# Queries of the first and fourth cross-attention: two split products per head in place of folded query weights

### What is the reference?

```python
q_hk  = (hidden_q @ Wq.T).reshape(b, s, H, K)            # H = 16 heads, K = 128, hidden width 512
q_big = jnp.einsum('bshk,hkq->bshq', q_hk, w_kc_q)       # 384 per head
q_r   = jnp.einsum('bshq,hqr->bhsr', q_big, W_qr)        # R = 64
k_r   = jnp.einsum('bld,hdr->bhlr', kv_rope, W_kr)       # D_C = 128
scores = jnp.einsum('bhsr,bhlr->bhsl', q_r, k_r)
attn  = softmax(scores)
```

### Which lines change?

`whole` is gone. `head` multiplies Wq of one head with the tokens as a split product (3 x 4 matmuls of 128x512) and `query` multiplies the result with the folded rest of the weights as a second split product (3 matmuls of 128x512). The high part of Wq is made by ScalarE (`weights`) and the low part by GpSimd (`weights_low`). High and low parts of the first product (`qh_hi`, `qh_lo`) and of the rest of the weights (`nn_hi`, `nn_lo`) are made by ScalarE and VectorE from PSUM. Wq is packed transposed on the host. Some buffers move, and semaphores are counted anew; the second cross-attention has only new counts.

```diff
@@ TensorE, folded(st)
-                def whole(i):
-                    w = wx_pair[i % 2]
-                    pe.wait_ge(sem("second_got"), p2 + i + 1)
-                    for j in range(2):
-                        if i:
-                            pe.wait_ge(sem("wf_lo"), c0 + 2 * i + j - 1)
-                        for k in range(KT):
-                            m = pe.matmul(bank[4 + j][:, k * P:(k + 1) * P], w[:, j * 512 + k * P:j * 512 + (k + 1) * P],
-                                          nn[:, j * P:(j + 1) * P], start=True, stop=True)
-                        m.then_inc(sem("wf_ready"), 1)
+                def head(h):
+                    pe.wait_ge(sem("wq_lo"), w0 + h + 1)
+                    if h >= 2:
+                        pe.wait_ge(sem("qk_lo"), h0 + h - 1)
+                    three(bank[4 + h % 2][:, :], [(w[h % 2][:, k * P:(k + 1) * P], a[:, k, :]) for w, a in
+                                                  ((wx_hi, xf_hi), (wx_hi, xf_lo), (wx_lo, xf_hi)) for k in range(KT)]
+                          ).then_inc(sem("first_ready"), 1)
 
                 def query(h):
-                    pe.wait_ge(sem("wf_lo"), c0 + h + 1)
+                    l, i = slice(h % 2 * P, (h % 2 + 1) * P), h // 2 % 2
+                    pe.wait_ge(sem("qk_lo"), h0 + h + 1)
+                    pe.wait_ge(sem("second_got"), n0 + h // 2 + 1)
                     if h >= 2:
                         pe.wait_ge(sem("ql_lo"), h0 + h - 1)
-                    three(bank[6 + h % 2][:, :], [(w[h % 2][:, k * P:(k + 1) * P], a[:, k, :]) for w, a in
-                                                  ((wf_hi, xf_hi), (wf_hi, xf_lo), (wf_lo, xf_hi)) for k in range(KT)]
-                          ).then_inc(sem("ql_ready"), 1)
+                    three(bank[6 + h % 2][:, :], [(nn_hi[i][:, l], qh_hi[h % 2]), (nn_hi[i][:, l], qh_lo[h % 2]),
+                                                  (nn_lo[i][:, l], qh_hi[h % 2])]).then_inc(sem("ql_ready"), 1)
...
                 middle(0)
                 narrow(0)
-                whole(0)
+                pe.wait_ge(sem("second_got"), n0 + 1)
                 norm_transposes(st)
                 pe.wait_ge(sem("xn_lo"), KT * (before(st, "xsplit") + 1))
-                for i in range(H // 2 - 1):
-                    if st == "x0" and i == 1:
+                for h in range(H):
+                    if st == "x0" and h == 2:
                         first_context()
-                    middle(i + 1)
-                    query(2 * i)
-                    narrow(i + 1)
-                    query(2 * i + 1)
-                    whole(i + 1)
+                    head(h)
+                    if h % 2 == 0 and h + 2 < H:
+                        middle(h // 2 + 1)
+                    elif h % 2 and h + 1 < H:
+                        narrow(h // 2 + 1)
+                    if h:
+                        query(h - 1)
                 scores(st, 0)
-                query(H - 2)
+                query(H - 1)
                 scores(st, 1)
-                query(H - 1)
@@ ScalarE, folded(st)
+                def weights(h):
+                    act.wait_ge(sem(f"wx_in{h // 2 % 2}"), 16 * (12 * ci + h // 4 + 1))
+                    if h >= 2:
+                        act.wait_ge(sem("first_ready"), h0 + h - 1)
+                    copy(wx_hi[h % 2], wx_pair[h // 2 % 2][:, h % 2 * 512:(h % 2 + 1) * 512], "wq_hi")
...
+                if xi:
+                    act.wait_ge(sem("x_added"), TT * STAGES.index(st))
+                weights(0)
                 middle(0)
+                weights(1)
                 narrow(0)
-                whole(0)
-                whole(1)
                 tokens_high(st, xf_hi)
...
@@ VectorE, folded(st)
+                narrow(0)
                 tokens_low(st, xf_hi)
+                for h in range(H):
+                    if st == "x0" and h % 2 == 0:
+                        rope(h // 2)
+                    if st == "x0" and h == 2:
+                        first_context()
+                    head(h)
+                    if h % 2 and h + 1 < H:
+                        narrow(h // 2 + 1)
+                    if h:
+                        query_low(st, h - 1)
@@ GpSimd
+            def weights_low(st, h):
+                pool.wait_ge(sem("wq_hi"), before(st, "wqsplit") + h + 1)
+                pool.tensor_tensor(wx_lo[h % 2], wx_pair[h // 2 % 2][:, h % 2 * 512:(h % 2 + 1) * 512],
+                                   wx_hi[h % 2].bitcast(F32), ALU.subtract).then_inc(sem("wq_lo"), 1)
+
             def rope():
+                weights_low("x0", 0)
+                weights_low("x0", 1)
...
                     pool.tensor_tensor(to[:, :, half:DC], of[:, :, 0:half], sin[:, :, half:DC], ALU.mult
                                        ).then_inc(sem("krot_done"), 1)
+                    if b < B - 1:
+                        weights_low("x0", 2 * b + 2)
+                        weights_low("x0", 2 * b + 3)
@@ host
-            parts = [Wq[h * P:(h + 1) * P] for h in hs]
+            parts = [tiles(Wq[h * P:(h + 1) * P].T) for h in hs]
```

More of the change, by code:

```diff
@@ L102, in per_stage @@
                  pre=int(st != "a2"), split=H if c["split"] else 0, xsplit=int(bool(c["split"])),
-                 wsplit=H if c["split"] else 0, csplit=int(bool(c["split"])))
+                 wqsplit=H if c["split"] else 0, wksplit=H if c["split"] else 0, csplit=int(bool(c["split"])))
     elif st in XL:
-        n.update(xsplit=1, wsplit=H * (st == "x1"))
+        n.update(xsplit=1, wqsplit=H, wksplit=H * (st == "x1"), ranks=H if st == "x1" else H // 2,
+                 second=2 * H if st == "x1" else H // 2)
     elif st in ("f0", "f1"):
@@ L286, in program @@
         wx_pair = [wq_pair[:, 0:2432], carve(2432)]
+        qh_hi, qh_lo = [[carve_r(T) for _ in range(2)] for _ in range(2)]
+        nn_hi, nn_lo = [[carve_r(256) for _ in range(2)] for _ in range(2)]
+        mt = wg[:, 0:256]
+        assert at[0] <= probs_at
+        at[0] = probs_at
         xf_hi = carve_r(KT * T).rearrange("p (k t) -> p k t", k=KT)
[L288 to L291, removed]
+        wx_hi, wx_lo = [[carve_r(512) for _ in range(2)] for _ in range(2)]
+        assert at[0] <= probs_at + 4 * LK
         xf_lo = xnT_r[:, :].rearrange("p (k t) -> p k t", k=KT)
@@ L418, in _, with query_weights @@
             sp.dma_start(const[:, :], io["const"][:, 0:NRESIDENT]).then_inc(sem("const_in"), 16)
-            def query_weights(st, h0):
+            def query_weights(st):
                 pack = io["q_" + st]
@@ L425, in load @@
                     if i >= 2:
-                        sp.wait_ge(sem("wf_ready"), h0 + 2 * i - 2)
+                        sp.wait_ge(sem("wq_lo"), before(st, "wqsplit") + 2 * i - 2)
+                        sp.wait_ge(sem("second_ready"), before(st, "second") + i - 1)
                     sp.dma_start(wx_pair[i % 2], pack[i]).then_inc(sem(f"wx_in{i % 2}"), 16)
@@ L435, in opening_context @@
             def opening_context():
-                load = query_weights("x0", 0)
+                load = query_weights("x0")
                 load(0)
@@ L457, in opening_context @@
                     sp.dma_start(io["kvf"][b], raw[b % 3]).then_inc(sem("kvf_out"), 16)
-                sp.wait_ge(sem("wf_ready"), H - 2)
+                sp.wait_ge(sem("wq_lo"), H - 2)
+                sp.wait_ge(sem("second_ready"), H // 2 - 1)
                 for h in range(4):
@@ L492, in latent_xattn @@
                     if st == "x3":
-                        load = query_weights(st, h0)
+                        load = query_weights(st)
                         load(0)
@@ L504, in latent_xattn @@
                             load(i)
-                        sp.wait_ge(sem("wf_ready"), h0 + H - 2)
+                        sp.wait_ge(sem("wq_lo"), before(st, "wqsplit") + H - 2)
+                        sp.wait_ge(sem("second_ready"), before(st, "second") + H // 2 - 1)
                     else:
                         for h in range(2, H):
-                            sp.wait_ge(sem("wk_lo"), H + h - 1)
-                            sp.wait_ge(sem("wf_ready"), h0 + h - 1)
+                            sp.wait_ge(sem("wk_lo"), before(st, "wksplit") + h - 1)
+                            sp.wait_ge(sem("wf_ready"), before(st, "ranks") + h - 1)
                             sp.dma_start(w1_head[h % 2], io["q_x1"][h]).then_inc(sem(f"wx_in{h % 2}"), 16)
-                        sp.wait_ge(sem("wk_lo"), H + H)
-                        sp.wait_ge(sem("wf_ready"), h0 + H)
+                        sp.wait_ge(sem("wk_lo"), before(st, "wksplit") + H)
+                        sp.wait_ge(sem("wf_ready"), before(st, "ranks") + H)
                     for h in range(4):
@@ L536, in load_q @@
                     if "q" in c["split_terms"] and not first:
-                        sp.wait_ge(sem("wq_lo"), before(st, "wsplit") + i)
+                        sp.wait_ge(sem("wq_lo"), before(st, "wqsplit") + i)
                     elif c["qr"]:
```

(125 more changed lines are left out.)

### What does the profiler show before the change?

The page is one execution under the profiler, slowest core; times in us unless marked ns, Lnnn a source line. Parts: engine busy times, 40 slices in busy tenths (PEclk is TensorE's granted clock), DMA queues, the critical chain, the costliest instruction groups (busy, mean ns, idle before and its releaser), DMA issues. The chain is left out here.

```text
span 2852.8 us, 37993 instructions
## 1 busy us (share of the span) xinstructions
PE 2575.1 (90%) x13632; PEld 2018.6 (71%) x13647; DVE 1538.7 (54%) x2739; ACT 1108.9 (39%) x1927; POOL 882.4 (31%) x606
## 2 busy tenths in 40 slices
PE   8999989997989999996999667799759999979996
PEld 6899857886866699975777444455428899858872
DVE  5677633334236677724444674533562777435556
ACT  2576513333323366642333332111103666523332
POOL 2455402222437655511222492000000455203320
PEclk9999989998999999998999788899879999999997
DMA  7312121221332212141333341012014121423320
GB/s 254 140 75 93 67 62 58 66 69 44 96 134 82 69 65 70 45 173 62 108 104 95 129 152 34 20 48 66 23 63 155 45 75 60 157 73 101 101 74 15
DMA packets 79619, 244.03 MB, mean 86 GB/s; under 512 B 8099, under 2 KB 20899, under 8 KB 71184
## 3 DMA queue, kind: packets, MB, share of 16 engines
q1 hardware_dynamic: 69280, 195.80, 20.7%
q0 software_dynamic: 10224, 46.69, 4.9%
HBM read 220.41 MB, written 22.05 MB: 85 GB/s over the span
## 5 line engine op out<-in xcount | busy, mean ns | idle before, releaser
L2422 POOL TENSOR_TENSOR arena<-arena 128x1024 f32<-128x1024 f32 x192 | 363.9, 1896 | 827.6 <-DVE arena L1868 827.6
L663 PE MATMUL bank<-arena_r 128*128 128x256 f32 (+1 forms) x2688 | 431.8, 306 | 1.5 <-DVE xnT_r L1852 1.5
L663 PEld LDWEIGHTS bank<-arena_r 128*128 128x128 f32 x2688 | 357.9, 190 | 23.3 <-issue 5.3
L1323 ACT ACTIVATE arena_r<-bank 128x512 fp32r<-128x512 f32 x446 | 262.9, 594 | 228.7 <-PE bank L832 174.7
L926 PE MATMUL banks<-arena_r 128*128 128x512 f32 x1344 | 348.3, 410 | 0.8 <-POOL arena_r L2494 0.7
L1323 ACT ACTIVATE arena<-banks 128x512 f32<-128x512 f32 (+2 forms) x276 | 157.9, 572 | 401.8 <-PE banks L971 209.2
L926 PEld LDWEIGHTS banks<-arena_r 128*128 128x128 f32 x1344 | 249.5, 190 | 65.3 <-issue 8.2
L1971 DVE TENSOR_TENSOR arena_r<-bank,arena_r 128x512 fp32r<-128x512 f32 x384 | 263.4, 686 | 38.7 <-ACT arena_r L1323 37.9
L2494 POOL TENSOR_TENSOR arena_r<-wq,arena_r 128x1024 fp32r<-128x1024 f32 (+1 forms) x48 | 83.1, 1731 | 633.4 <-ACT arena_r L1323 633.4
L663 PE MATMUL banks<-arena_r,kv_r 128*128 128x512 f32 x768 | 257.8, 416 | 1.3 <-DVE arena L1924 1.3
L1348 ACT ACTIVATE arena<-banks,arena 128x1024 f32<-128x1024 f32 x192 | 214.4, 1117 | 74.7 <-DVE arena L1864 74.7
(11 more groups left out here) (267 smaller groups left out, 4347.9 us busy)
## 6 DMA issues: line engine op xcount, KB each, us to landing
arena_r<-kvx SPq DMA_DIRECT2D x32, 1024.0 KB, 5.1
kvx<-arena_r SPq DMA_DIRECT2D x8, 2048.0 KB, 6.3
wq<-in_q_a SPq DMA_DIRECT2D x32, 512.0 KB, 3.5
wo<-in_o_a SPq DMA_DIRECT2D x64, 256.0 KB, 3.0
wq_pair<-in_o_x SPq DMA_DIRECT2D x48, 320.0 KB, 3.8
wq_pair<-in_q_x SPq DMA_DIRECT2D x16, 704.0 KB, 4.1
wq_pair<-in_q_x SPq DMA_DIRECT2D x8, 1216.0 KB, 5.4
arena<-in_q_x SPq DMA_DIRECT2D x8, 1216.0 KB, 5.6
```

Of the source, the lines that this page charges most:

```text
L663: m = pe.matmul(out, w, a, start=start and n == 0, stop=stop and n == len(parts) - 1)
L1323: act.activation(out, in_, ACT.Copy).then_inc(sem(name), 1)
L2422: pool.tensor_tensor(probs[n % 4], probs[n % 4], xinv[n % 4].broadcast_to([P, LK]), ALU.mult).then_inc(sem("normed_x"), 1)
```

### What were the times without the change?

| | before |
|---|---|
| profiled execution | 2854.54 us |
| its span | 2852.8 us |
| mean granted TensorE clock | 0.948 |
| TensorE matmuls, busy | 2575.1 us, 90% of the span |
| VectorE, ScalarE, GpSimd, busy | 54%, 39%, 31% |
| mean of one maximum over 128x1024 scores (VectorE) | 1222 ns |
| mean of one exponential over 128x1024 (ScalarE) | 1117 ns |
| mean of one normalisation of 128x1024 (GpSimd) | 1896 ns |

### What was expected?

TensorE was taken to bound both stages while the queries are made. The terms -7.7 (fold), -3 (opening), +5 (softmax start) and +1 (rope) summed to about -5 us, giving 2849 us, range 2842 to 2857.

### Faster or slower?

The kernel needs nearly the same time, 0.20% more.

The kernel became slower: 2861.41 us, median of 20 runs (2857.98 to 2863.55), against 2854.88 us before (20 runs, 2851.31 to 2859.54). The ratio is 1.0020 with a 95% interval of 1.0013 to 1.0027. A gain of 0.2% was forecast.

The account below looks back on a forecast made before the run.

Parts of the forecast that it names:

- TensorE bounds both stages: Both changed stages: while the queries are made, TensorE works without a gap, so its own sum sets the pace.
- a pair of heads gains 0.48 us: Queries, both stages: 1.88 us of fold go, about 1.40 us of short matmuls come; 7.7 us gained over eight pairs per stage.
- the token path starts about 3 us earlier: Opening: the first pair's fold no longer precedes the token transposes; a late full clock may eat part; 3 us gained, both stages.
- some pairs may wait for the rope: x0: GpSimd's subtractions stand between its rope products, VectorE's rope ahead of the new low parts; 1 us lost.
- a ring of ScalarE, GpSimd, VectorE and TensorE that closes late: x0: every pair waits about 1.5 us, with a late clock in both openings; ends at 2860 us; slower had 0.13.
- the start of the softmax loses the long products that filled its waits: End of queries: one short query left as fill, TensorE idles some 2.5 us more per stage; 5 us lost in both.

### Why was the prediction wrong?

The kernel became 0.20% slower (2854.88 to 2861.41 us, medians of 20 runs); 2849 us had been forecast, in a range up to 2857. The main cause lies in the first cross-attention: GpSimd's new subtractions, and the rope work behind them, delay VectorE, and VectorE delays TensorE. (The rope is the turning of the context, shared by GpSimd and VectorE.) With GpSimd's work put behind the normalisation, and the low part of a head's product put ahead of the rope in VectorE's list, the kernel took 2855.82 us, 1.0000 of before (0.9992 to 1.0009): the whole slowdown is gone. With the change in the fourth cross-attention alone it took 0.9990 (0.9979 to 1.0000).

- That TensorE bounds both stages, and that a pair of heads gains 0.48 us: right in mechanism. A pair went from 9.83 to 9.42 us in the fourth cross-attention, 0.41 us, so 6.6 us over sixteen pairs and not 7.7: the two short products that replace the fold took 1.47 us and not 1.40.
- That the token path starts about 3 us earlier, as the fold no longer stands ahead of the transposes, counted as 3 us for both stages: this step failed. The prediction counted only TensorE's list there. In the first cross-attention the transposes were then bound by VectorE, whose normalisation grew from 1.92 to 4.86 us beside GpSimd's new work, and one step on 128x4 elements from 0.16 to 1.14. They waited 4.06 us, and the first product with the tokens started at 24.58 us, where it had started at 24.67 with one more `middle` done. Holding GpSimd back until the normalisation had ended brought 3.33 us. The term was also too large by itself: of the 3.48 us of that fold (15.77 to 19.25), 1.88 already stood in the gain of the pair. In the fourth cross-attention GpSimd's subtractions came after the normalisation, which took 1.92 us, and the stretch from the first matmul to the first product with the tokens fell from 14.12 to 10.50 us. Of these 3.62 us, 1.88 are the fold as already counted and 1.45 a `middle` that moved behind, so only 0.3 were gained: the transposes now waited 0.94 us for VectorE and then took 3.68 us in place of 2.25. In the first one the same stretch went from 13.85 to 13.62, by the same count a loss of 3.1.
- That some pairs may wait for the rope, counted as 1 us: this step was mis-sized. One wait of 1.55 us came at 52 us, 1.56 us of slower clock behind it, and 0.44 us later. Putting the low part ahead of the rope brought 3.91 us. As the strongest way to the slower side the prediction had named a ring of ScalarE, GpSimd, VectorE and TensorE that closes late, but as 1.5 us on every pair; here it was one long wait and what the clock made of it.
- That the start of the softmax loses the long products that filled its waits, 5 us in both stages: right in mechanism, and a little less in size. With the first scores put ahead of the last head, so that 3.6 us of products lie behind them again, the first mix (the start of the softmax's steady rounds) came 2.19 us earlier in the fourth cross-attention, so about 4.4 us in both. By the two traces, the stretch from the first scores to the first mix lost 4.9 us of products in each stage but became only 2.27 us shorter in the fourth and 3.48 in the first. That is 2.6 and 1.4 us more of waiting, 4.0 in both; the first stage lost less, as TensorE had idled 1.36 us ahead of its first turn already before.

The sum now, up to the first mix: -6.6 for the fold, +2.8 for the openings (+3.1 and -0.3), +3.9 for the rope and its clock, +4.0 to +4.4 for the start of the softmax make +4.1 to +4.5. The two traces show +4.6 (+5.36 and -0.76). The medians are 6.5 us apart, with an interval of about 3.7 to 7.7, so 1.9 us are not assigned. The two failed terms were forecast as -3 and +1 and came as about +2.8 and +3.9.

On the first of them, VectorE held up beside GpSimd, the Trainium skill, "SBUF — State Buffer", section "Who interferes with whom", says that a VectorE instruction with two inputs in SBUF contends with a GpSimd instruction that reads SBUF, that one in a two-port mode contends with GpSimd too, and that whichever comes second is blocked in full, not slowed in proportion. This case's trace agrees: the small step, which has two inputs in SBUF, ends 0.02 us after GpSimd's subtraction (12.83 and 12.81 us), and VectorE's subtractions with one input in PSUM kept their 0.41 and 0.68 us while GpSimd worked (55.00 and 54.41 us in the trace after the change, GpSimd busy from 54.38). The normalisation reads one tensor from SBUF; whether it ran in a two-port mode no run here shows. The prediction had no term for either of the two.

### What carries over to other kernels?

Work moved to an idle engine is not free if that engine shares something with one on the critical path: look at what the other engines do in the microseconds in which the new instructions will run, and not at their share of the span. When a long step ahead of a wait is removed, look for the next thing that bounds that wait, and for what the removed step was hiding elsewhere, here the first maximum, exponential and normalisation. In an engine's list, put first what another engine waits for next, and behind it the work whose own inputs may be late.

### What did the runs show of the hardware?

A wait of 1.55 us on TensorE, after 10 us at a granted clock of 1.00, was followed by one of 0.58 over 3.6 us, in the trace after the change: most of that stretch went at 1.2 GHz, and the work in it took 1.56 us longer. In the run with GpSimd held back until the normalisation had ended, a wait of 1.54 us at the same place was followed by seven matmuls in 2.73 us in place of 1.89. But the wait of 1.41 us in the opening of the first cross-attention had rows at either speed behind it: in two runs whose openings held the same two edits, the first product with the tokens took 4.98 us in one and 2.99 in the other. What follows such a wait thus differed by 2 us between two runs. The Trainium skill, "TensorE: Matmul & The Clock Gate", section "What's actually happening", says that the point at which the clock rises in a kernel varies from run to run; the two openings agree. In the first cross-attention's opening, in the trace after the change, the clock column reads 1.00 throughout, although the 16 transposes took 3.68 us there as they did in the fourth, where it reads 0.50 from 2146.3 to 2150.1 us; the length of the rows was the safer sign.
